# Turning and composing the weights of the second cross attention inside the drain of the causal attention before it

**Profiler page.** How to read it: one execution, slowest core, us unless ns; L and a number is a source line. 1 busy time by engine, 2 the same in 40 slices (tenths; PEclk the granted TensorE clock), 3 DMA queues, 4 the chain that set the end, 5 groups by cost and what they waited for, 6 DMA issues and landing times. The chain is left out here.

```text
span 1283.3 us, 27632 instructions
## 1 busy us (share of the span) xinstructions
PE 1113.5 (87%) x10294; PEld 878.1 (68%) x10295; DVE 973.5 (76%) x2377; ACT 868.3 (68%) x1652; POOL 544.5 (42%) x601
## 2 busy tenths in 40 slices
PE   6649999986976799999879999999999848888885
PEld 3327777785355477777668888988888725666664
DVE  5936777758667599999837777777777748999996
ACT  5627888853446588888737666666666528888885
POOL 3956766620056133333310101111111176999993
PEclk9968999987989699999989999999999959999999
DMA  4000000020000200000010000000000000000000
GB/s 111 1 7 2 2 2 2 2 53 1 1 1 1 58 2 2 2 2 2 2 32 1 1 2 1 2 1 2 1 1 2 1 2 2 9 10 9 18 10 18
DMA packets 23255, 12.20 MB, mean 10 GB/s; under 512 B 8906, under 2 KB 22806, under 8 KB 23126
## 3 DMA queue, kind: packets, MB, share of 16 engines
q1 hardware_dynamic: 22550, 10.44, 3.3%
q10 hardware_dynamic: 576, 0.00, 0.0%
HBM read 8.34 MB, written 2.10 MB: 8 GB/s over the span
## 5 line engine op out<-in xcount | busy, mean ns | idle before, releaser
L1616 POOL TENSOR_TENSOR xattn_rstd<-xattn_ve,pow_half 128x1 f32<-128x1 f32 x32 | 17.6, 549 | 331.4 <-DVE xattn_ve L1855 331.4
L1818 DVE TENSOR_REDUCE xattn_negmax<-psum 128x4 f32<-128x308 f32 x128 | 61.3, 479 | 92.8 <-PE psum L1691 92.8
L1759 ACT ACTIVATE xattn_uv<-psum 128x616 f32<-128x616 f32 x124 | 84.7, 683 | 41.4 <-PE psum L1668 41.4
L1764 ACT ACTIVATE xattn_sc<-xattn_sc 128x308 f32<-128x308 f32 x128 | 58.9, 460 | 64.3 <-DVE xattn_sc L1825 60.7
L905 POOL TENSOR_TENSOR xattn_sc<-xattn_sc,xattn_negmax 128x616 f32<-128x616 f32 x64 | 77.7, 1214 | 52.1 <-DVE xattn_negmax L1189 52.1
L1668 PE MATMUL psum<-ctxT,xattn_at 96*128 96x154 f32 x512 | 89.5, 297 | 1.5 <-DVE xattn_bt L1871 1.4
L1128 ACT ACTIVATE attn_pT<-psum 128x1024 f32<-128x1024 f32 x64 | 65.3, 1020 | 34.4 <-PE psum L1006 34.4
L1194 DVE TENSOR_REDUCE attn_negmax<-psum 128x8 f32<-128x1024 f32 x64 | 77.8, 1216 | 14.1 <-PE psum L988 14.1
L1691 PE MATMUL psum<-xattn_uv,xT 128*128 128x308 f32 x256 | 87.6, 423 | 0.9 <-DVE xattn_uv L1874 0.9
L1668 PE MATMUL psum<-ctxT,xattn_bt 96*128 96x154 f32 x512 | 87.9, 294 | 0.0
L1194 DVE TENSOR_REDUCE ffn_negmax<-psum 128x8 f32<-128x1024 f32 x64 | 78.1, 1220 | 8.0 <-PE psum L988 8.0
(11 more groups left out here) (322 smaller groups left out, 3339.9 us busy)
## 6 DMA issues: line engine op xcount, KB each, us to landing
x<-in_x_dram SPq DMA_DIRECT2D x8, 256.0 KB, 4.9
out_dram<-x SPq DMA_DIRECT2D x8, 256.0 KB, 2.8
front_cin<-in_ctx_dram SPq DMA_DIRECT2D x4, 231.0 KB
w_gate<-in_L_ffn_w_gate_dram SPq DMA_DIRECT2D x1, 512.0 KB, 4.4
w_up<-in_L_ffn_w_fc_dram SPq DMA_DIRECT2D x1, 512.0 KB, 6.7
w_down<-in_L_ffn_w_proj_dram SPq DMA_DIRECT2D x2, 256.0 KB, 6.1
xattn_wq<-in_L_xattn_Wq_dram SPq DMA_DIRECT2D x1, 512.0 KB, 4.8
xattn_wo<-in_L_xattn_Wo_dram SPq DMA_DIRECT2D x1, 512.0 KB, 8.0
```

Of the source, the lines that this page charges most:

```text
L1616: nc.gpsimd.tensor_tensor(rstd[:, b % 2:b % 2 + 1], ve[:, b % 2:b % 2 + 1], core.pow_half[:, 0:1], ALU.pow).then_inc(rstd_done, 1)
L1759: nc.scalar.activation(uv[:, n % 2, :, :, 2 * nk * j:2 * nk * (j + 1)], core.psum[:, bank:bank + 2, 0:WIDE].rearrange("p u (b k) -> p u b ...
L1764: nc.scalar.activation(probabilities(u), probabilities(u), ACT.Exp, scale=scale).then_inc(p_ready, 1)
L1818: nc.vector.tensor_reduce(negmax[:, u % 2, :], scores(u), X_AXIS, ALU.max, negate=True).then_inc(max_step, 1)
```

**Timings so far.**

| what | value |
|---|---|
| median of three runs | 1284.59 us (1284.15 to 1284.7) |
| profiled execution | 1285.14 us, its span 1283.3 us |
| busy, share of span | PE 87%, DVE 76%, ACT 68%, POOL 42% |
| 630 to 640 us (last steps of the causal attention) | PE busy 7.35 of 10 us, granted clock 1.00 |
| 640 to 650 us (its drain) | PE busy 4.50 of 10 us, granted clock 0.68 |
| 650 to 660 us (turning and composing) | PE busy 7.71 of 10 us, granted clock 0.81 |
| 660 to 670 us (first contexts) | PE busy 9.11 of 10 us, granted clock 1.00 |
| 700 to 800 us (inside the cross attention) | PE busy 98.86 of 100 us, granted clock 1.00 |

**Computes.**

```python
def _L1_xattn_ref(x, context, Wq, Wk, Wv, Wo, bo):
    q = x @ Wq                    # 128 -> 1024
    k = context @ Wk              # 96 -> 1024
    v = context @ Wv
    q, k, v = (split into 16 heads of 64)
    sim = jnp.einsum('bhid,bhjd->bhij', q, k) * SCALE
    attn = jax.nn.softmax(sim, axis=-1)
    out = jnp.einsum('bhij,bhjd->bhid', attn, v)
    return out @ Wo + bo
...
x = _layernorm(x + _L1_attn_ref(x, L1_attn_Wq, L1_attn_Wk, L1_attn_Wv, L1_attn_Wo), axis=-1)
x = _layernorm(x + _L1_xattn_ref(x, ctx_768, L1_xattn_Wq, L1_xattn_Wk, L1_xattn_Wv, L1_xattn_Wo, L1_xattn_bo), axis=-1)
```

**Patch.** The 24 transposes and the 32 composing products (64-row matmuls), with the six copies out of PSUM that belong to them, leave the head of the cross attention and are placed behind steps 32 to 37 of the causal attention's loops on TensorE, ScalarE and VectorE. They use the PSUM banks of its scores (0 to 3) and of its turned probabilities (4, 5); the products of the values, which had banks 4 to 7 of their own, now go to banks 0 to 3, and therefore wait for both copies of `at`. `at` and `bt` outlive the causal attention's stage in a scratch that covers both stages; the natural weights move to that scratch too. The contexts no longer wait for anything at the head of their stage.

```diff
-                     close_v_bias=None, last=False, residual_bias=None, value_mean=None):
+                     close_v_bias=None, last=False, residual_bias=None, value_mean=None, compose=None):
...
+        if compose is not None:
+            PAIRS = H // 2
+            cq, ck_, cv, co, at, bt = compose
+            wqT, wkT, wvT = st.sb("wqT", [128, PAIRS, C]), st.sb("wkT", [128, PAIRS, CC]), st.sb("wvT", [128, PAIRS, CC])
+            wq_turned, wk_turned, wv_turned, wqT_done, wkT_done, wvT_done = (st.sem(n) for n in (
+                "wq_turned", "wk_turned", "wv_turned", "wqT_done", "wkT_done", "wvT_done"))
+            a_ready, b_ready, a_even, a_odd, b_even, b_odd = (st.sem(n) for n in ("a_ready", "b_ready", "a_even", "a_odd", "b_even", "b_odd"))
...
+                def turn_weights(w, rows, bank, ready):
+                    for k in range(PAIRS):
+                        mm = nc.tensor.transpose(core.psum[:, bank + k // 4, (k % 4) * rows:(k % 4 + 1) * rows], w[:, k * 128:(k + 1) * 128],
+                                                 core.ident[0:rows, 0:rows])
+                    mm.then_inc(ready, 1)
+
+                def compose_keys():
+                    pe.wait_ge(wqT_done, 1)
+                    pe.wait_ge(wkT_done, 1)
+                    for k in range(PAIRS):
+                        for a in range(2):
+                            rows = slice(D64 * a, D64 * a + D64)
+                            mm = nc.tensor.matmul(core.psum[0:CC, 2 * a + k // 4, (k % 4) * C:(k % 4 + 1) * C], wkT[rows, k, :], wqT[rows, k, :],
+                                                  start=True, stop=True, tile_position=(D64 * a, 0))
+                    mm.then_inc(a_ready, 1)
+
+                def compose_values():
+                    pe.wait_ge(a_even, 1)
+                    pe.wait_ge(a_odd, 1)
+                    pe.wait_ge(wvT_done, 1)
+                    for k in range(PAIRS):
+                        for a in range(2):
+                            rows = slice(D64 * a, D64 * a + D64)
+                            mm = nc.tensor.matmul(core.psum[0:CC, 2 * a + k // 4, (k % 4) * C:(k % 4 + 1) * C], wvT[rows, k, :], co[rows, k, :],
+                                                  start=True, stop=True, tile_position=(D64 * a, 0))
+                    mm.then_inc(b_ready, 1)
+
...
+                    if compose is not None and t == B:
+                        pe.wait_ge(arrived, 16 * len(later))
+                        pe.wait_ge(shifted, 2 * B)
+                        turn_weights(cq, C, 0, wq_turned)
+                        turn_weights(ck_, CC, 2, wk_turned)
+                    if compose is not None and t == B + 1:
+                        pe.wait_ge(pT_ready, 2 * B)
+                        turn_weights(cv, CC, 4, wv_turned)
+                        compose_keys()
+                    if compose is not None and t == B + 3:
+                        compose_values()
...
+                    if compose is not None and t == B:
+                        act.wait_ge(wk_turned, 1)
+                        nc.scalar.activation(wkT[:, :, :].rearrange("p (a k) c -> p a (k c)", a=2), core.psum[:, 2:4, 0:4 * CC], ACT.Identity).then_inc(wkT_done, 1)
+                    if compose is not None and t == B + 1:
+                        act.wait_ge(wv_turned, 1)
+                        nc.scalar.activation(wvT[:, :, :].rearrange("p (a k) c -> p a (k c)", a=2), core.psum[:, 4:6, 0:4 * CC], ACT.Identity).then_inc(wvT_done, 1)
+                    if compose is not None and t == B + 3:
+                        act.wait_ge(a_ready, 1)
+                        nc.scalar.activation(at[:, :, 0, :], core.psum[0:CC, 0:2, :].rearrange("p a (k c) -> p (a k) c", k=4), ACT.Identity).then_inc(a_even, 1)
+                    if compose is not None and t == B + 5:
+                        act.wait_ge(b_ready, 1)
+                        nc.scalar.activation(bt[:, :, 0, :], core.psum[0:CC, 0:2, :].rearrange("p a (k c) -> p (a k) c", k=4), ACT.Identity).then_inc(b_even, 1)
...
+                    if compose is not None and t == B:
+                        dve.wait_ge(wq_turned, 1)
+                        nc.vector.tensor_copy(wqT[:, :, :], core.psum[:, 0:2, :].rearrange("p a (k c) -> p (a k) c", k=4)).then_inc(wqT_done, 1)
+                    if compose is not None and t == B + 2:
+                        dve.wait_ge(a_ready, 1)
+                        nc.vector.tensor_copy(at[:, :, 1, :], core.psum[0:CC, 2:4, :].rearrange("p a (k c) -> p (a k) c", k=4)).then_inc(a_odd, 1)
+                    if compose is not None and t == B + 4:
+                        dve.wait_ge(b_ready, 1)
+                        nc.vector.tensor_copy(bt[:, :, 1, :], core.psum[0:CC, 2:4, :].rearrange("p a (k c) -> p (a k) c", k=4)).then_inc(b_odd, 1)
...
-def build_attention64(core, name, wq, wk, wv, wo, later=(), out_bias=None, pooled=None, next_bias=None):
+def build_attention64(core, name, at, bt, later=(), out_bias=None, pooled=None, next_bias=None):
...
-                def turn_weights():
-                    for w, rows, bank, ready in ((wq, C, 0, wq_turned), (wk, CC, 2, wk_turned), (wv, CC, 4, wv_turned)):
-                        for k in range(PAIRS):
-                            mm = nc.tensor.transpose(core.psum[:, bank + k // 4, (k % 4) * rows:(k % 4 + 1) * rows], w[:, k * 128:(k + 1) * 128],
-                                                     core.ident[0:rows, 0:rows])
-                        mm.then_inc(ready, 1)
-
-                def compose():
-
-                    pe.wait_ge(wqT_done, 1)
-                    pe.wait_ge(wkT_done, 1)
-                    for k in range(PAIRS):
-                        for a in range(2):
-                            rows = slice(D64 * a, D64 * a + D64)
-                            mm = nc.tensor.matmul(core.psum[0:CC, 2 * a + k // 4, (k % 4) * C:(k % 4 + 1) * C], wkT[rows, k, :], wqT[rows, k, :],
-                                                  start=True, stop=True, tile_position=(D64 * a, 0))
-                    mm.then_inc(a_ready, 1)
-                    pe.wait_ge(wvT_done, 1)
-                    for k in range(PAIRS):
-                        for a in range(2):
-                            rows = slice(D64 * a, D64 * a + D64)
-                            mm = nc.tensor.matmul(core.psum[0:CC, 4 + 2 * a + k // 4, (k % 4) * C:(k % 4 + 1) * C], wvT[rows, k, :], wo[rows, k, :],
-                                                  start=True, stop=True, tile_position=(D64 * a, 0))
-                    mm.then_inc(b_ready, 1)
-
...
                 def first_contexts():
-                    pe.wait_ge(a_even, 1)
-                    pe.wait_ge(a_odd, 1)
-                    pe.wait_ge(b_even, 1)
-                    pe.wait_ge(b_odd, 1)
...
-                turn_weights()
-                compose()
                 first_contexts()
...
-                act.wait_ge(wk_turned, 1)
-                nc.scalar.activation(wkT[:, :, :].rearrange("p (a k) c -> p a (k c)", a=2), core.psum[:, 2:4, 0:4 * CC], ACT.Identity).then_inc(wkT_done, 1)
-                act.wait_ge(wv_turned, 1)
-                nc.scalar.activation(wvT[:, :, :].rearrange("p (a k) c -> p a (k c)", a=2), core.psum[:, 4:6, 0:4 * CC], ACT.Identity).then_inc(wvT_done, 1)
-                act.wait_ge(a_ready, 1)
-                nc.scalar.activation(at[:, :, 0, :], core.psum[0:CC, 0:2, :].rearrange("p a (k c) -> p (a k) c", k=4), ACT.Identity).then_inc(a_even, 1)
-                act.wait_ge(b_ready, 1)
-                nc.scalar.activation(bt[:, :, 0, :], core.psum[0:CC, 4:6, :].rearrange("p a (k c) -> p (a k) c", k=4), ACT.Identity).then_inc(b_even, 1)
...
-                dve.wait_ge(wq_turned, 1)
-                nc.vector.tensor_copy(wqT[:, :, :], core.psum[:, 0:2, :].rearrange("p a (k c) -> p (a k) c", k=4)).then_inc(wqT_done, 1)
-                dve.wait_ge(a_ready, 1)
-                nc.vector.tensor_copy(at[:, :, 1, :], core.psum[0:CC, 2:4, :].rearrange("p a (k c) -> p (a k) c", k=4)).then_inc(a_odd, 1)
-                dve.wait_ge(b_ready, 1)
-                nc.vector.tensor_copy(bt[:, :, 1, :], core.psum[0:CC, 6:8, :].rearrange("p a (k c) -> p (a k) c", k=4)).then_inc(b_odd, 1)
...
+                at, bt = sb("xattn1_at", [CC, H // 2, 2, C]), sb("xattn1_bt", [CC, H // 2, 2, C])
+                build_attention8(core, "attn1", T, None, None, None, transposed=(4, 5, 6), causal=True, guard=True,
+                                 later=xattn1_weights, close_wo=core.wT[:, 7, :], compose=(w_q, w_k, w_v, w_o, at, bt))
+                build_attention64(core, "xattn1", at, bt, later=ffn1_weights + gate_weights, out_bias=inp['L1_xattn_bo'],
+                                  pooled=pooled, next_bias=inp['L1_ffn_bo'])
...
```

More of the change, by code:

```diff
@@ L1555, in build_attention64 @@
     with Stage(core, name) as st:
[L1556 to L1560, removed]
         uv = st.sb("uv", [C, 2, 2, GS, PADDED])
@@ L1575, in build_attention64 @@
```

(15 more changed lines are left out.)

**Predicted.** The cross attention's head was taken as a serial chain, the stage behind it as bound by TensorE. Head 9.4 us shorter, drain 4.4 longer: 5.0 gained, less 1.5 for the clock: 3.5 us, so 1281.1 us (1279.4 to 1282.9).

**Outcome.** Change in run time: -0.39%.

The changed kernel took 1280.28 us (median of six runs, 1276.99 to 1281.11), the kernel before 1284.65 us (six runs, 1284.15 to 1285.56): a ratio of 0.9961, 95% interval 0.9948 to 0.9974, so 4.4 us faster. In a second set, beside the experiments, it took 1279.04 us (ten runs) against 1285.25 us (twenty runs), ratio 0.9955 (0.9939 to 0.997). The profiled execution of the first set took 1279.51 us.

The account below looks back on a forecast made before the run.

Parts of the forecast that it names:

- The head's 9.4 us: Head of the cross attention: a serial chain of turning, copying and composing, 650.63 to 659.99 us; these 9.4 us leave.
- the stage behind keeps an earlier start: Cross attention behind its head: bound by TensorE, so an earlier start should last to the end.
- The drain's growth: Drain of the causal attention: the inserted work makes it end 4.4 us later at full clock.
- The last weighing: Drain: step 32's sixteen transposes and the keys' weights copy precede ScalarE's closing copies, which it awaits; about 2.2 us.
- The next close step: Drain: turning the values and composing the keys, about 3 us of work, delay it by 1.4 us.
- the turn of x behind it: Drain: composing the values waits for both copies of `at` and holds the next turn of x by another 1.4 us.
- the steps at the end: Drain: later closing steps give back 0.6 us of the delay from composing the values.
- The clock term: Start of the contexts: they pay the restart at half clock, about 1.5 us lost; counted in the forecast.
- 2 us for values composed at half clock: Drain: composing the values at half clock would lose another 2 us; not counted in the forecast.
- the forecast of 3.5 us: Whole kernel: gain of 5.0 us at full clock, less about 1.5 us for the contexts' clock restart.
- the forecast range: Whole kernel's time: between 1279.4 and 1282.9 us, with 1281.1 us predicted.
- The way to the other side: Drain: half clock throughout doubles turning and composing, copies queue, the drain grows 9 to 10 us; time 1285 us.

**Why the prediction was right, and where its terms were off.**

**The main cause.** The weights' turning and composing was a serial chain at the head of the cross attention, during which the attention itself stood still: the contexts started 9.66 us after the causal attention's last copy. With the change they start 0.31 us after it, while the drain that took the work in, counted from the weighing of step 32 (the last but one of the causal attention) to its last copy, grew from 15.31 to 17.95 us. So about 9.4 us left and 2.6 came back, and the weighing of step 32 lies 27.76 us ahead of the first scoring of the cross attention instead of 34.47. That gain of 6.7 us reaches the end of the cross attention whole: from its first scoring to its last one all eight traces take about 348.6 us. In the trace pair both come 4.08 us earlier, since the changed kernel had entered the stretch 2.63 us late.

**That the chain and not the clock is the gain** was tested. With TensorE's share of the work done a second time in the drain of the kernel before, unread, and the head left in place, the granted clock was 1.00 over the whole boundary (0.68 and 0.81 before), and the stretch 33.25 us: 1.2 us less than before (1.7 us less than in a second trace of the kernel before). The other 5.5 us (33.25 - 27.76) come only when the chain leaves the head; this split is a difference of single traces. That kernel took 1285.13 us against 1285.25, no difference. From the other side, with the chain left out altogether the stretch fell to 27.33 us although the contexts began at half clock, and the kernel took 1280.69 us.

**The head's 9.4 us** were predicted from the two ends of the chain, and they went as forecast; that the stage behind keeps an earlier start was right too, as the equal 348.6 us show.

**The drain's growth was over-estimated**: 4.4 us were forecast, 2.64 measured at full clock. The engine order was read rightly and the sizes were not. The last weighing was to be held 2.2 us by the sixteen transposes and a copy of the keys' weights on ScalarE; it was held 1.6 us (5.96 us instead of 4.35 behind the weighing of step 32), since the transposes, put at about 2 us, took 1.70 us (640.47 to 642.17) and began while the turn of x before them still ran. With that one copy put behind the closing copies that the weighing waits for, the distance was 4.44 us: the copy's place in ScalarE's order cost 1.5 of the 1.6 us. The Trainium skill, in "Perfetto Trace Analysis", section "Tensor Engine Instruction (MATMUL, LD_WEIGHTS)", says that ScalarE and VectorE work strictly first in, first out; the traces agree, as that distance shows. The rest of the over-estimate lies further on. The next close step was to come 1.4 us later, the turn of x behind it another 1.4, and the steps at the end were to give back 0.6; the traces show 1.1, 0.7 and 0.9, each counted from the mark before it. The close steps that the drain already had ran at full clock too (a 128-wide transpose 0.27 instead of 0.44 us), which the sum of delays had left at the old durations; that this makes up all of the 1.2 us over-estimated there was not tested by itself.

**The clock term fitted one trace and not the other.** The prediction took 1.5 us off because the contexts would start at half clock, and left out 2 us for values composed at half clock. In the first trace of the changed kernel the clock did not fall in this stretch, so the term was zero; in a second trace of the same kernel it fell twice, once in the drain (643.1 to 646.5 us, with 1.54 us more) and once in the contexts (656.7 to 660.1 us, 1.67 us more), and the stretch was 30.98 us. The step that failed is to have put one fixed price on the clock: the same kernel runs this stretch with half clock and without. Even in the second trace the values were composed at full clock (1.99 us, as in the first); half clock fell on the turning of the values ahead of them. The Trainium skill ("TensorE: Matmul & The Clock Gate", section "What's actually happening") says that the activity window behind the clock is free-running and calls the slow matmuls at a kernel's start "run-variable". The two traces agree, for a boundary inside the kernel: 27.76 and 30.98 us. With 28 unread transposes in the drain's gaps the clock stayed at 1.00 and the stretch was 27.75 us.

**So the forecast of 3.5 us fits one kind of execution and not the other.** The gain of this stretch is 6.7 us where the clock holds: 9.4 less 2.6. In the second trace the drain grew by 4.2 us (19.49 against 15.31) and the contexts lost 1.7, which leaves 3.5 us (34.47 - 30.98): the sizes that were forecast, but with half clock in the drain as part of the cause, where the forecast had counted full clock. The measured medians, 4.4 us in one set and 6.2 in the other, lie between. That the first set came so near the forecast is in part luck: the two wrong terms, 4.4 for 2.6 us of drain and 1.5 for no loss of clock, both make the gain of a run at full clock too small, by 3.2 us together, and the second set's median of 1279.04 us lies just below the forecast range. Stages that the change does not touch move single runs as well: the changed kernel's first trace entered the drain 2.6 us late, its second at 635.39 us, beside 635.02 and 635.62 of the kernel before, so the change did not slow the stages ahead.

**The way to the other side**, half clock through the whole drain and a time of 1285 us, did not come: neither of the two traces of the changed kernel shows half clock in the drain for longer than from 643.1 to 646.5 us. The slowest of its sixteen runs took 1284.31 us, but that set's kernel before had a median of 1285.25.

**What stays open** is how often the clock falls in this drain; two traces of the changed kernel show that it can, not with what chance. That the upper group of runs is made by this stretch alone is not shown: against the first trace, the second also lost 1.7 us at the cross attention's end and 1.5 us in the last attention. Behind the cross attention's last scoring, where nothing was changed, the eight traces take from 263.6 to 267.5 us to their end, a spread wider than the forecast gain.

**What to carry to other kernels.**

Independent preparation at the head of a stage is a serial chain that the drain of the stage before can take in; what it costs there is read from the in-order queue of each engine: in this case one 0.81 us copy placed ahead of the closing copies cost 1.5 us, because ScalarE also waited there for the copy's input. Here leaving the work out altogether gained hardly more than hiding it (27.33 against 27.76 us): with the drain left sparse, half clock stood in that trace from 646.6 to 656.9 us, and the contexts took 3.0 us longer. A change at a stage boundary should be judged from more than one trace, by the distance between two marks around it, not by the whole span.

**What was unexpected of the hardware.**

The same kernel had half clock at different places in different executions, and one stretch took 27.76 or 30.98 us. In the kernel that left turning and composing out, the contexts, at half clock for their first 6.2 us, took 12.52 us to the first scoring where they took 9.51 at full clock: 3.0 us, where 1.5 to 2 had been expected. And 28 unread transposes in the gaps of a drain cost nothing (17.95 us to the last copy with and without them).
